# Backward edge part of a two-layer graph network: ten steps deep, pair layout, merging within 256 edges

### What is the reference?

```python
h = jnp.maximum(_layernorm(x), 0.0)
x = x + _L0_gnn_ref(h, edge_attr_128, edge_weight, src, dst, ...)
h = jnp.maximum(_layernorm(x), 0.0)
x = x + _L1_gnn_ref(h, edge_attr_32, edge_weight, (src, dst), ...)

def _L0_gnn_ref(...):               # attention over the edges, then a gated mix and a feed-forward
    k, q, v = node_emb @ Wk, node_emb @ Wq, bond_emb @ Wv
    logits = sum_d(k[src] * q[dst]) / sqrt(d) + basic_attn * W_dis
    att = segment_softmax(logits, dst)
    he = segment_sum(v * att, dst)
    beta = sigmoid(concat([he, node_emb, he - node_emb]) @ W_beta)
    he = beta * node_emb + (1 - beta) * he
    out = relu(layernorm(he, ln1_g, ln1_b) @ W_ff1) @ W_ff2
    return layernorm(out + he)

def _L1_gnn_ref(...):               # continuous-filter convolution
    h = x @ w_in + b_in
    Wij = (ssp(f_ij @ w_f1 + b_f1) @ w_f2 + b_f2) * rcut_ij
    agg = segment_sum(h[dst] * Wij, src)
    return ssp(agg @ w_o1 + b_o1) @ w_o2 + b_o2
```

### Which lines change?

- The second part's lags go from 4 to 10, with more buffers (rings of 4 and 8), and the loop body holds 8 groups.
- Mean and reciprocal deviation of the destination rows, which the first part has already computed, are spilled with the rows; the second part no longer computes them.
- Tables of scatter indices and source rows for all groups are made once, at the start, and stored to DRAM (`put_dram`, `row_dram`).
- Two 128-feature rows stand interleaved, so that one `bn_stats` over 256 elements gives the statistics of two rows; the small combining steps go.
- The gate's logit is a product of POOL (the `u` half) and one of DVE (the `he` half), then one reduction; the TensorE products for it go.
- The count of earlier equal sources is an accumulating pass of DVE under a mask (`earlier`); POOL's mask products and TensorE's column products for it go.
- The residual sums, the softplus sum and the output's base move from POOL to DVE; the scaling by the edge weight moves to ACT, and the bias `b_in` becomes a product of TensorE.
- Messages are merged within 256 edges, not 512. Two rows for one `agg` entry can now stand in one group, so the adds go in pairs, and the second pair waits until the first has landed. The third part's adds to `out` are split in the same way.

```diff
+    XW = 2 * T * D + 4 * T
+    XD = XW - T * D
...
-                    held(sp, sp_passed, f_got[a.slot(U)], a.landed(0, 2 * T))
-                    sp.dma_start(spill(xd_dram, at_p), f_x[:, a.slot(2), T:]).then_inc(f_xd_out[a.slot(U)], 16)
+                    held(sp, sp_passed, f_xn_done, a.done())
+                    sp.dma_start(col_of(xd_dram, at_p), f_xs[:, a.slot(2), T * D:]).then_inc(f_xd_out[a.slot(U)], 16)
...
+                dve.wait_ge(idx_all, 48)
+                dve.wait_ge(made_too, 1)
+                dve.tensor_tensor(all_more, all_idx[:, 1], all_idx[:, 2], ALU.is_equal)
+                dve.tensor_copy(all_rows[:, :, 0], all_idx[:, 0]).then_inc(put_all, 1)
+                dve.wait_ge(put_all, 1)
+                dve.scalar_tensor_tensor(all_put, all_more, float(N + 1), all_idx[:, 1], ALU.mult, ALU.add).then_inc(put_all, 1)
+                dve.tensor_tensor(all_rows[:, :, 1], trash[:].rearrange("p (g t) -> p g t", g=1).to_broadcast([P, EG, T]),
+                                  all_rows[:, :, 0], ALU.subtract).then_inc(put_all, 1)
...
+                act.wait_ge(put_all, 3)
+                act.dma_start(put_dram.rearrange("(g p) t -> p g t", p=P), all_put).then_inc(tables_out, 16)
+                act.dma_start(row_dram.rearrange("(g p) (a t) -> p g a t", p=P, a=2), all_rows).then_inc(tables_out, 16)
...
-                def b_before(a):
-
-                    s = a.slot(2)
-                    held(pool, pool_passed, b_eq_done, a.done())
-                    held(pool, pool_passed, b_tot_done, a.done(2))
-                    for j in range(T):
-                        last = pool.tensor_tensor(b_tri[:, s, j], b_eq[:, s, j * R + j * P:j * R + (j + 1) * P], upper[:], ALU.mult)
-                    last.then_inc(b_tri_done, 1)
...
+                def b_store(j):
+                    def step(a):
+
+                        k = a.slot(U)
+                        if j == 0:
+                            held(pool, pool_passed, b_out_done, a.done())
+                            held(pool, pool_passed, b_loaded2[k], a.landed(0, 5))
+                        scatter(pool, out, b_put_idx[:, a.slot(DEEP), j:j + 1], b_out[:, k, j * D:(j + 1) * D], N - 1, b_put[k])
+                    return step
+
+                def b_add(j):
+                    def step(a):
+
+                        k = a.slot(U)
+                        if j == 0:
+                            held(pool, pool_passed, b_idx_done, a.done())
+                            held(pool, pool_passed, b_totc_done, a.done())
+                            held(pool, pool_passed, b_added[2], a.landed(1))
+                            held(pool, pool_passed, b_added[3], a.landed(1))
+                        elif j == 2:
+                            held(pool, pool_passed, b_added[0], a.landed())
+                            held(pool, pool_passed, b_added[1], a.landed())
+                        added(pool, agg, b_agg_idx[:, k, j:j + 1], b_tot[:, k, j], AGG_ROWS - 1, True, b_added[j])
+                    return step
+
+                def b_products(a):
+
+                    s = a.slot(2)
+                    held(pool, pool_passed, b_u_done, a.done())
+                    held(pool, pool_passed, b_arg_done, a.done(2))
+                    pool.tensor_tensor(half_of(b_prod[:, s], 0), b_u[:, a.slot(U)], wb_h_b, ALU.mult).then_inc(b_uprod_done, 1)
+
+                walk(pool, EG, [(SOLO, 10, b_add(0)), (SOLO, 10, b_add(1)), (EACH, 10, b_store(0)), (EACH, 10, b_store(1)),
+                                (SOLO, 10, b_add(2)), (SOLO, 10, b_add(3)), (EACH, 0, b_products), (EACH, 10, b_store(2)),
+                                (EACH, 10, b_store(3))], (1, 5, T), ROUND, DEEP)
...
+                def c_store(j):
+                    def step(a):
+                        if j == 0:
+                            held(pool, pool_passed, c_res_done, a.done())
+                            held(pool, pool_passed, c_stored[2], a.landed(1))
+                            held(pool, pool_passed, c_stored[3], a.landed(1))
+                        elif j == 2:
+                            held(pool, pool_passed, c_stored[0], a.landed())
+                            held(pool, pool_passed, c_stored[1], a.landed())
+                        added(pool, out, c_lead[:, a.slot(DEEP), j:j + 1], c_res[:, a.slot(U), j], N - 1, False, c_stored[j])
+                    return step
+
+                walk(pool, EG, [(SOLO, 3, c_store(0)), (SOLO, 3, c_store(1)), (OCTO, 0, c_gather(0)), (OCTO, 0, c_gather(1)),
+                                (SOLO, 3, c_store(2)), (SOLO, 3, c_store(3)), (OCTO, 0, c_gather(2)), (OCTO, 0, c_gather(3))],
+                     (1, 2, T), ROUND)
...
                 def b_dots(a):
 
+                    s = a.slot(2)
+                    dve.wait_ge(b_he_done, a.done())
+                    dve.tensor_tensor(half_of(b_prod[:, s], 1), tiles(B_HE), wb_he_b, ALU.mult).then_inc(b_prod_done, 1)
+                    dve.wait_ge(b_prod_done, a.done())
+                    dve.wait_ge(b_uprod_done, a.done())
+                    after(dve, b_ex_done, a.done(2))
+                    dve.reduce_sum(b_arg[:, s], b_prod[:, s].rearrange("p (j h) d -> p j (h d)", h=2), axis=mybir.AxisListType.X)\
+                       .then_inc(b_arg_done, 1)
...
                 def b_residual(a):
 
                     s = a.slot(2)
                     dve.wait_ge(b_o_done, a.done())
-                    after(dve, b_yn_done, a.done(1))
-                    dve.tensor_tensor(b_y[:], b_w[:, s], tiles(B_O), ALU.add).then_inc(b_y_done, 1)
+                    dve.wait_ge(b_rstdw_done, a.done())
+                    after(dve, b_x1_done, a.done(1))
+                    for j in range(T):
+                        last = dve.scalar_tensor_tensor(one_of(b_y, j), b_un[:, s, j], b_root[:, a.slot(U), j:j + 1], tiles(B_O)[:, j],
+                                                        ALU.mult, ALU.add)
+                    last.then_inc(b_y_done, 1)
                     dve.wait_ge(b_y_done, a.done())
-                    b_yst.on_vector(dve, a, b_y)
+                    after(dve, b_lny_done, a.done(2))
+                    for q in range(NP):
+                        last = dve.bn_stats(b_ybn[:, s, q * 6:(q + 1) * 6], b_y[:, q * 2 * D:(q + 1) * 2 * D])
+                    last.then_inc(b_ybn_done, 1)
+
+                def b_result(a):
+
+                    s, k = a.slot(2), a.slot(U)
+                    rows = rows_of(b_xs[:, a.slot(DEEP)])
+                    dve.wait_ge(b_rstdy_done, a.done())
+                    after(dve, b_u1_done, a.done(U))
+                    after(dve, b_lnz_done, a.done(2))
+                    for j in range(T):
+                        last = dve.scalar_tensor_tensor(one_of(b_x1[:, k], j), one_of(b_y, j), b_rstdy[:, s, j:j + 1], rows[:, j],
+                                                        ALU.mult, ALU.add)
+                    last.then_inc(b_x1_done, 1)
+                    dve.wait_ge(b_x1_done, a.done())
+                    for q in range(NP):
+                        last = dve.bn_stats(b_zbn[:, s, q * 6:(q + 1) * 6], b_x1[:, k, q * 2 * D:(q + 1) * 2 * D])
+                    last.then_inc(b_zbn_done, 1)
...
                 def b_sources(a):
 
-                    s, k = a.slot(2), a.slot(U)
-                    dve.wait_ge(b_loaded[k], a.landed(0, 9))
-                    after(dve, b_idx_done, a.done(2))
-                    dve.tensor_copy(b_srcf[:, s], b_idx[:, k, 0]).then_inc(b_srcf_done, 1)
-
-                    dve.tensor_tensor(b_more[:], b_idx[:, k, 1], b_idx[:, k, 2], ALU.is_equal).then_inc(b_more_done, 1)
-                    dve.wait_ge(b_more_done, a.done())
-                    after(dve, b_put[k], a.landed(U, T))
-                    dve.scalar_tensor_tensor(b_out_idx[:, k], b_more[:], float(N + 1), b_idx[:, k, 1], ALU.mult, ALU.add)\
-                       .then_inc(b_out_idx_done, 1)
-                    dve.wait_ge(b_srcf_done, a.done())
+                    s, k, d = a.slot(2), a.slot(U), a.slot(DEEP)
+                    count = b_tot[:, k, :, FF]
+                    dve.wait_ge(b_loaded2[k], a.landed(0, 5))
                     after(dve, b_tot_done, a.done(2))
                     for j in range(T):
-                        last = dve.tensor_scalar(b_eq[:, s, j * R:(j + 1) * R], b_src[:, k], b_srcf[:, s, j:j + 1], None, ALU.is_equal)
+                        last = dve.tensor_scalar(b_eq[:, s, j], b_src[:, k, j // 2 * 2 * P:(j // 2 + 1) * 2 * P],
+                                                 b_rowsf[:, d, 0, j:j + 1], None, ALU.is_equal)
                     last.then_inc(b_eq_done, 1)
-
...
                 def b_messages(a):
 
-                    s, k = a.slot(2), a.slot(U)
+                    s = a.slot(2)
                     dve.wait_ge(b_hh_done, a.done())
-                    b_zst.wait_rstd(dve, a)
-                    for j in range(T):
```

(170 more changed lines are left out.)

378 lines of the change are left out of this document (177 added, 201 removed).

### What did one profiled run look like?

The page is one execution under the profiler, slowest core; times in us unless marked ns, Lnnn a source line. Parts: engine busy times, 40 slices in busy tenths (PEclk is TensorE's granted clock), DMA queues, the critical chain, the costliest instruction groups (busy, mean ns, idle before and its releaser), DMA issues. The chain is left out here.

```text
span 3617.2 us, 51265 instructions
## 1 busy us (share of the span) xinstructions
PE 2715.4 (75%) x11378; PEld 1837.9 (51%) x11378; DVE 2610.5 (72%) x8401; ACT 2254.4 (62%) x5884; POOL 2462.2 (68%) x1831
## 2 busy tenths in 40 slices
PE   4788888888888888886788888888888864444443
PEld 3455545555555455553567677676766752222221
DVE  6999999999999999996787777777777731111111
ACT  4898889889889889885555555555555522222221
POOL 4777777677677667672366666666666677888887
PEclk9999999989889899897666566665666655555555
DMA  6633332333333333322132222222222212222222
GB/s 221 246 111 112 97 115 97 99 110 97 105 103 103 105 97 110 100 98 87 42 66 65 51 65 53 65 65 51 65 54 63 53 17 30 31 31 32 31 31 30
DMA packets 236178, 289.79 MB, mean 80 GB/s; under 512 B 119633, under 2 KB 146056, under 8 KB 235958
## 3 DMA queue, kind: packets, MB, share of 16 engines
q1 hardware_dynamic: 147078, 198.64, 17.5%
q0 software_dynamic: 81536, 62.76, 11.6%
q10 hardware_dynamic: 7344, 26.36, 1.8%
HBM read 153.61 MB, written 135.74 MB: 80 GB/s over the span
## 5 line engine op out<-in xcount | busy, mean ns | idle before, releaser
L1002 PEld LDWEIGHTS bank<-w_c,room 128*128 128x128 f32 x3136 | 452.6, 229 | 187.2 <-issue 111.7
L460 POOL DMA_INDIRECT room<-in_x_dram,room x392 | 461.9, 1178 | 104.9 <-issue 97.1
L1002 PE MATMUL bank<-w_c,room 128*128 128x128 f32 x3136 | 490.1, 321 | 55.6 <-ACT room L895 30.5
L575 POOL TENSOR_TENSOR room<-room 128x1024 f32<-128x1024 f32 x98 | 232.2, 2369 | 261.4 <-ACT room L913 260.1
L989 PE MATMUL bank<-room,w_c 128*128 128x512 f32 x784 | 390.9, 622 | 0.0
L913 ACT ACTIVATE room<-room 128x128 f32<-128x128 f32 x784 | 328.7, 491 | 96.1 <-DVE room L783 96.0
L1194 POOL DMA_INDIRECT out_dram<-room x196 | 307.9, 1571 | 66.5 <-issue 58.9
L1172 POOL DMA_INDIRECT agg<-room x196 | 311.1, 1587 | 60.5 <-issue 54.8
L1560 PE MATMUL bank<-room 128*128 128x64 f32 (+1 forms) x1568 | 348.1, 395 | 0.0
L559 POOL TENSOR_TENSOR room<-room,wb_row 128x1024 f32<-128x1024 f32 x98 | 229.0, 2337 | 153.7 <-DVE room L701 152.7
L1560 PEld LDWEIGHTS bank<-room 128*128 128x128 f32 x1568 | 323.7, 304 | 0.0
(11 more groups left out here) (205 smaller groups left out, 6975.4 us busy)
## 6 DMA issues: line engine op xcount, KB each, us to landing
room<-in_x_pairs_dram SPq DMA_DIRECT2D x98, 512.0 KB, 4.4
out_dram<-room SPq DMA_DIRECT2D x98, 512.0 KB, 2.7
agg<-zeros ACTq DMA_DIRECT2D x50, 512.0 KB
room<-in_dst_row_dram SPq DMA_DIRECT2D x49, 256.5 KB
room<-in_attrT_dram SPq DMA_DIRECT2D x49, 256.0 KB
xd_dram<-room SPq DMA_DIRECT2D x49, 256.0 KB, 3.0
q_dram<-room SPq DMA_DIRECT2D x49, 256.0 KB, 4.7
room<-q_dram SPq DMA_DIRECT2D x49, 256.0 KB
```

What stands on the lines that cost most here:

```text
L460: pool.indirect_dma_start(to, None, dram, bass.IndirectOffsetOnAxis(ap=index, axis=0), bounds_check=last_row, oob_is_err=False).then_inc(s ...
L575: pool.tensor_tensor(d_out[:, k], d_out[:, k], d_xc[:, k].rearrange("p (j d) -> p j d", j=TD), ALU.add)\
L1002: last = pe.matmul(tiles(D_O)[:, j], d_rz[:, e * H2 + h, j * P:(j + 1) * P], w2_c[:, h], start=(h == 0), stop=(h == H2 - 1))
```

### What were the times without the change?

| | |
|---|---|
| time, median of 3 | 3615.03 us (3611.71 to 3617.57) |
| the profiled execution | 3618.89 us; span 3617.2 us |
| busy over the span | PE 75%, DVE 72%, ACT 62%, POOL 68% |
| granted TensorE clock over the span | 0.732 of full speed |
| first edge group of the second part, first POOL result | at 1742.6 us |
| `agg` adds in the second part, 2000 to 2800 us | 127, four to a group |
| issue to landing, `agg` add | 3.1 us at least, 3.2 median |
| issue to landing, `out` add of the third part | 3.3 us median |
| POOL in the third part, one group | four adds and four gathers, each 0.3 us behind the last |

### What was predicted before the run?

Latency within few groups was taken as the old bound, VectorE as the new: 49 x (25.2 - 20.7) = 220 us less, fill and drain 50 more, tables 25 more, net about 145 less: 3470 us, range 3390 to 3555.

### Did it help?

The edit saved 9.4% of the run time.

The changed kernel takes 3276.24 us, the median of 4 runs (3275.15 to 3279.02), against 3616.3 us: a ratio of 0.906 (95% interval 0.9045 to 0.9076), 340 us less. The forecast was 145 us less. The profiled span is 3275.4 us, 341.8 us under the span before.

What follows compares the result with a forecast made beforehand.

Steps and rivals of the forecast that it cites:

- this bound: Second part before the change: latency within few groups, with in-order lists, and beside it TensorE's 21.8 us a group.
- the sum for VectorE: Second part: VectorE's work summed to 19 us a group, making it the bound at 20.7 us with remaining waits.
- ScalarE's term: Second part: ScalarE gains the weight scaling and comes to some 15.5 us a group.
- TensorE's and GpSimd's terms: Second part: TensorE falls to some 14 us a group, GpSimd to some 15 us.
- Fill and drain: Second part: six more steps to fill and drain the pipeline, about 50 us more.
- the tables: Before the first part: making the tables ahead costs about 25 us more.
- The third part was called unchanged: Third part: bound by GpSimd's issues; split adds two gathers apart cover the 3.2 us landing, so its time stays.
- The feared case: Second part: ScalarE and TensorE wait twice a step over the shared bank; step 25 us, total 3,690 us; slower: 0.07.

### Why the prediction missed the size

**The main cause of the gain is depth.** The lag of a piece is the number of ticks by which it runs behind the first. With all of the new work but the short lags of old (0 to 4 in place of 0 to 10), the kernel took 3672.07 us and the second part 1258.6 us; with the long lags 3276.24 and 863.9 us; before the change 1275.6 us for that part. The cuts by themselves are worth 17 us there, no more than the spread of the kernel before, and the long lags 395 us once the cuts are made. In the short form VectorE is busy 373 of 600 us and waits in every step on ScalarE, which waits on TensorE and on VectorE; in the long form it is busy 578 of 600. The forecast read this bound rightly: each group's chain was waited for, with few groups under way and in-order lists.

**Cuts matter only behind the depth.** With the long lags and as many small TensorE products put back as the change took away, the second part took 951.2 us and TensorE was busy 594 of 600 us. So the lighter TensorE is worth 87 us, but only when nothing else is waited for. What the long lags would give with all of the old work on every engine wasn't tried. An estimate: if VectorE were then the bound, with its old 19.2 us a step and 0.6 us of waits, the step would be 19.8 us in place of 25.2, 265 us less in 49 steps, and 39 us of longer fill and drain leave about 225 of the 412 us. By this estimate depth is the larger share in either order, and the rest takes lags and cuts together.

**The step that failed is the sum for VectorE**: the forecast put its work at 19 us a group and, with 1.7 us of waits, the step at 20.7 us. Which engine becomes the bound was right: with VectorE's count of equal sources done twice, about 1.6 us of passes a group more, the second part took 946.8 us, 1.7 us a group more. But the step is 16.0 us. Two terms were too large: VectorE is occupied 15.4 us a step, not 19; it waits 0.6 us (21.5 us in 37.5 steps), not 1.7. 49 steps of 4.7 us (20.7 less 16.0) are the 230 us by which the two were too large.

The larger of the two fits a misreading. The forecast took a mean duration, 386 ns, for a 128-wide pass, and neighbouring VectorE records overlap: the row of that pass itself had 40.6 us for 125, 325 ns each. Of the changed kernel, 152 passes of 343 ns fill 42.5 us, not 52.1. Summed over all VectorE rows from 1900 to 2500 us, count times mean gives 684 us, 18.3 a step, near the 19 of the forecast, while 578 us are occupied. ScalarE's term has the same mark: 15.5 us in the forecast, 15.2 by count times mean, 12.3 occupied (459.53 us in 37.5 steps). The forecast doesn't list the rows of its sums: that they are sums of means fits these totals and isn't shown. It called 19 "as much as now", but the 685.54 of 900 us before was occupied time; by count times mean that stretch had 837 us, 23.4 a step. Occupied time in fact fell from 19.2 to 15.4 us a step. TensorE's and GpSimd's terms held: 14 us forecast and 14.1 measured, and 15 us forecast against 14.3, the gaps between DMA issues included.

**Part of VectorE's old time was GpSimd's.** Before the change, a 128x4 difference took 1.82 us while GpSimd's base sum ran beside it; timelines of VectorE and GpSimd in the kernel before, and VectorE's row of that line from 2000 to 2800 us:

```profile
2428.36 1.82 DVE L198 TENSOR_TENSOR room<-room 128x4 f32<-128x4 f32 x1
...
2428.31 1.84 POOL L1159 TENSOR_TENSOR room<-room,c_row 128x512 f32<-128x512 f32 x1
...
L198 DVE TENSOR_TENSOR room<-room 128x4 f32<-128x4 f32 x127 | 75.6, 595 | 4.4
```

The same line took 0.16 us at 2406.24. Were all 127 of the row so short, they would fill some 21 us in place of 75.6: by this estimate 1.7 us a step on this line alone. The change takes GpSimd's sums and mask products out and leaves one product a step. That one still costs: VectorE's four passes that mostly run beside it took 78.3 us in 37 groups, 2.1 us a group, against 1.13 us with no product beside them. With that product done twice the kernel took 3322.66 us, 46 us more, and the second part 50.5 us more, about 1.0 us a step. That is more than the 0.67 us (24.9 us for 37) that VectorE itself takes for a sum of that size with both inputs in SBUF.

**Fill and drain were about right.** 863.9 us less 49 steps of 16.0 us leaves 80 us; before, 1275.6 less 49 of 25.2 left 41. By this difference the deeper pipeline costs 39 us, against the forecast 50. It hangs on the step that is taken for both: 0.1 us of it is 5 us. From the start of the second part to its first add to `agg` it is 92.9 us before and 93.3 in the changed kernel, whose longer chain runs through shorter steps.

**The first part grew by 50 us, where the forecast put 25 for the tables.** GpSimd's third product of the first part starts at 68.67 us, where it started at 36.88, so 32 us go at the very start; the last sum of that part is 49.7 us late, so another 18 us are lost along it; what takes them stays open. At the start the DMA engines move small pieces. Of the changed kernel, and below it of the kernel before:

```profile
20.00:40.00 20.00, 0.00 (x0) 0.00 (x0) 6.75 (x15) 0.00 (x0) 1.99 (x1) 1.00 1.08 120
40.00:60.00 20.00, 0.00 (x0) 0.00 (x0) 2.71 (x6) 0.61 (x3) 0.00 (x0) 1.00 1.22 139
```

```profile
20.00:40.00 20.00, 0.06 (x1) 0.09 (x2) 16.82 (x41) 5.08 (x17) 7.10 (x4) 1.00 0.80 316
40.00:60.00 20.00, 14.95 (x60) 10.04 (x60) 13.12 (x46) 9.79 (x28) 13.88 (x11) 0.91 0.60 215
```

The engines are full (share 1.08 and 1.22) at 120 and 139 GB/s, and TensorE does nothing from 20 to 60 us, where it stood still from 20 to 40 before. The tables are read and stored in rows of four or eight numbers, 16 or 32 bytes: 33,596 packets of the first 80 us are under 512 bytes, 3,013 before. That these rows hold up the start is read from the two traces; no run left them out.

**The third part was called unchanged and grew by 19.7 us.** The forecast said that two gathers cover the landing of the split adds. Nearly: the waits for adds to land grew from 8.5 us (5.1 before adds, 3.4 before gathers) to 17.6 us (10.3 and 7.3). The rest is not landing: 196 adds and 196 gathers got 38 and 26 ns longer by their means, 12 us together, and why they did is open.

**The feared case didn't come.** The forecast's way to a slower kernel was that TensorE and ScalarE wait for each other over the bank they share and keep the step at 25 us. Such waits exist (22.2 us in 600 for TensorE's transposes behind that bank's copy), but VectorE is occupied all but 0.6 us of the step of 16.0.

### What carries over to other kernels?

When no engine is full (54 to 87% busy here) and each waits a little for the others, don't expect much of cut work alone; lengthen the lags of the in-order lists with it: here the cuts alone gave 17 us of the part, and the lags on top 395. Size the new bound by occupied time, the busy time of a stretch over its steps, and not by count times mean, which was 18% too much for VectorE here; the busy columns of its rows add up to 631 us for 578 occupied, still 9% too much. Once one engine is full, look at what holds it from outside: here a product on GpSimd cost the full VectorE 1.0 us, and a sum of that size on VectorE itself 0.67.

### What did the runs show of the hardware?

- A GpSimd elementwise instruction with two inputs holds up VectorE instructions with two inputs in SBUF: VectorE's 128x4 difference took 1.82 us beside a GpSimd sum of 1.84 us, and 0.16 us alone; four passes with both inputs in SBUF took 1.13 us alone, 2.70 beside one product, 3.17 beside two. The Trainium skill ("GPSIMD Engine Reference", Specifications) says that the two share their SBUF interfaces and contend when the VectorE instruction has two SBUF inputs or is in a two-port mode. This trace agrees: the difference was held for nearly the whole GpSimd sum, and two `bn_stats`, which read one input, took 0.75 us inside a GpSimd product (at 2138.04 us, in the run with the product done twice) and 0.75 us with no product beside them (at 2207.97).
- TensorE's granted clock in the second part was 0.61 of full speed before (a mix of 1.2 and 2.4 GHz), 0.61 with the new work on short lags, 0.75 in the changed kernel, and 0.79 with products added. TensorE was busy 87%, 74%, 88% and 99% of those 600 us. So the 21.8 us a step that TensorE took before were partly its slow clock: with the old number of products and the long lags the step was about 17.5 us with TensorE full. The two 128x512 products filled 118.5 us for 128 records before (0.93 us each), 77.9 us for 148 in the changed kernel (0.53), and 86.2 us for 140 with products added (0.62).
